# Unread matrix products added to TensorE's stream at four places of layer 1

## The edit

A function `keep_busy` issues products of the identity with 512 columns of `causal_row` (bf16) into a PSUM bank; nothing reads their result. It is called at four places: 16 products before the first batch is turned, 36 before the second, 4 behind each unit from number 6 to 23 (with the values of both batches copied out of `pM` first), and 20 behind the five units that follow `turn_m(0)`. `causal_row` is zero in the columns used.

```diff
@@ -773,6 +773,11 @@
+            def keep_busy(bank, count):
+
+                for i in range(count):
+                    nc.tensor.matmul(bank, identb[:, :], causal_row[:, 0:512], start=True, stop=True)
+
@@ -821,6 +826,9 @@
+            pe.wait_ge(sm["s_k1"], 11)
+            pe.wait_ge(sm["s_silu"], 2)
+            keep_busy(pT[:, 0, :], 16)
             turn_tokens(0)
             make_latents(0)
             make_q(0)
@@ -830,6 +838,8 @@
             pe.wait_ge(sm["s_bte"], 3)
             make_v(0)
+            pe.wait_ge(sm["s_lae"], 2)
+            keep_busy(pT[:, 0, :], 36)
             turn_tokens(1)
             make_latents(1)
             make_q(2)
@@ -958,10 +968,15 @@
                 if u == AFF0 + 9:
                     count_earlier()
+                if u == 6:
+                    pe.wait_ge(sm["s_v1e"], NC)
+                if u >= 6:
+                    keep_busy(pM[:, :], 4)
             turn_m(0)
             for u in range(NU, units_before(0)):
                 unit(u)
 
+            keep_busy(pM[:, :], 20)
             pe.wait_ge(sm["s_rkc"], 1)
             for n in range(NG * NSTEP + 2):
                 last_step = n >= NG * NSTEP
```

## The program it belongs to

```python
xn = _layernorm(x)                       # tokens are normalised
q = (x @ Wq + bq).reshape(B, T, H, D)
kv_latent = gelu(x @ Wkd + bkd)
lat = kv_latent[..., :L] + kv_latent[..., L:]
kv = lat @ Wku + bku
attn = einsum('bqhd,bkhd->bhqk', q, k) * scale
attn = softmax(where(causal, attn, -inf))    # needs each row's maximum
out = einsum('bhqk,bkhd->bqhd', attn, v) @ Wo + bo
...
eid = argmax(x @ centroids.T)            # one expert of 8 for each token
...
x = x + s * silu(ffn)
```

## The kernel as it stood

| | us |
|---|---|
| median of 3 runs | 591.21 |
| lowest, highest | 586.91, 594.67 |
| profiled execution: its time | 594.74 |
| profiled execution: its span | 592.9 |
| TensorE busy (matmul) | 492.3 (83%) |
| VectorE busy | 417.2 (70%) |
| ScalarE busy | 314.1 (53%) |
| GpSimd busy | 147.0 (25%) |

### One profiled run, no edit

One profiled execution on the slowest core, in us unless ns is written; L12 is line 12 of the kernel. 1 busy time (PEld: TensorE's weight loads), 2 busy tenths in 40 slices (PEclk: granted clock), 3 DMA queues, 4 the chain that ended last, 5 costly groups with the idle time before them and its releaser, 6 DMA issues. The chain is left out here.

```text
span 592.9 us, 10025 instructions
## 1 busy us (share of the span) xinstructions
PE 492.3 (83%) x3318; PEld 257.0 (43%) x3318; DVE 417.2 (70%) x1196; ACT 314.1 (53%) x624; POOL 147.0 (25%) x175
## 2 busy tenths in 40 slices
PE   3978899899960266856999999999999999999882
PEld 2546677644430122611233545445354454543331
DVE  7579945256640868998769888888878898884135
ACT  2434454465540374351366666766656667666673
POOL 3000005665773000011632012021020120211772
PEclk9989999999985576655679999999999999999996
DMA  4994199598335727940012003012030030000112
GB/s 125 249 136 50 39 283 282 146 275 210 34 32 128 173 108 217 312 141 12 31 46 80 28 14 100 10 41 78 13 91 25 13 101 9 19 10 9 28 40 76
DMA packets 100839, 56.56 MB, mean 95 GB/s; under 512 B 30314, under 2 KB 96132, under 8 KB 99588
## 3 DMA queue, kind: packets, MB, share of 16 engines
q1 hardware_dynamic: 95540, 50.67, 33.9%
q0 software_dynamic: 5248, 5.25, 5.2%
HBM read 40.58 MB, written 15.29 MB: 94 GB/s over the span
## 5 line engine op out<-in xcount | busy, mean ns | idle before, releaser
L1681 ACT ACTIVATE qk_mem<-pT 128x512 f32<-128x512 f32 (+3 forms) x320 | 146.5, 494 | 113.0 <-PE pT L885 109.9
L1377 DVE CUSTOM_DVE_ANT_0 pS<-pS,causal_row 128x640 f32<-128x640 f32 (+7 forms) x256 | 188.9, 780 | 19.0 <-PE pS L863 17.7
L863 PE MATMUL pS<-w1r 72*128 72x512 bf16 (+3 forms) x384 | 103.5, 362 | 7.5 <-DVE negm L1377 7.3
L885 PE MATMUL pT<-w1r 75*128 75x512 bf16 (+3 forms) x320 | 105.6, 344 | 4.7 <-ACT qk_mem L1681 1.8
L568 POOL TENSOR_SCALAR_AFFINE_SELECT qk_mem<-qk_mem 128x512 f32<-128x512 f32 x64 | 42.9, 670 | 217.5 <-ACT qk_mem L1681 192.4
L900 PE MATMUL pM<-qk_mem,xnT 128*32 128x512 f32 (+3 forms) x768 | 84.4, 511 | 7.2 <-DVE w2s L1453 4.1
L885 PEld LDWEIGHTS pT<-w1r 75*128 75x128 bf16 x320 | 33.1, 103 | 56.0 <-ACT qk_mem L1681 36.9
L863 PEld LDWEIGHTS pS<-w1r 72*128 72x128 bf16 x384 | 36.6, 106 | 38.0 <-DVE negm L1377 21.1
L517 POOL DMA_INDIRECT mem<-xn_rows,g_idx x24 | 23.3, 970 | 99.0 <-DVE s_idx L1228 86.2
L530 POOL DMA_INDIRECT acc_rows<-mem,s_idx x24 | 37.2, 1548 | 18.5 <-DVE mem L1267 9.5
L1377 DVE DVE_READ_ACCUMULATOR2_ANT negm<- 128x1 f32 x256 | 36.0, 141 | 0.0
(11 more groups left out here) (281 smaller groups left out, 744.4 us busy)
## 6 DMA issues: line engine op xcount, KB each, us to landing
w1r<-in_L_ffn_W_dram SPq DMA_DIRECT2D x24, 512.0 KB, 5.8
w1r<-q_scr SPq DMA_DIRECT2D x24, 192.0 KB
w1r<-k_scr SPq DMA_DIRECT2D x24, 192.0 KB
acc_rows<-mem SPq DMA_DIRECT2D x4, 1024.0 KB, 9.4
w1r<-acc_rows SPq DMA_DIRECT2D x16, 256.0 KB, 5.1
w2s<-in_L_ffn_W_dram SPq DMA_DIRECT2D x4, 768.0 KB, 13.0
mem<-in_L_ffn_w_dram SPq DMA_DIRECT2D x1, 2048.0 KB, 11.9
mem<-in_L_ffn_w_dram SPq DMA_DIRECT2D x8, 256.0 KB, 6.5
```

The costliest lines, as they stand in the source:

```text
L863: last = nc.tensor.matmul(pS[:, u % 2, at:at + w], stack(0, g)[0:KQ, h, qt * P:qt * P + P], stack(1, g)[0:KQ, h, k0:k0 + w], start=True, s ...
L885: nc.tensor.matmul(bank, stack(1, g)[0:KM, j, kt * P:kt * P + P], stack(0, g)[0:KM, j, q0:q0 + cols], start=True, stop=True).then_inc(sm[" ...
L1377: last = nc.vector.tensor_tensor_reduce(row, row, causal_row[:, S - keys:S], 1.0, -3.0e38, ALU.add, ALU.max, negm[:, j + h, qt:qt + 1])
L1681: nc.scalar.activation(pr1[:, n % 2, j, 0:cols], pT[:, j % 2, 0:cols], ACT.Exp, scale=SC1).then_inc(sm["s_e1"], 1)
```

## On the chip

Run time went up by 3.4%.

| | before | after |
|---|---|---|
| median us | 591.89 (4 runs) | 611.37 (4 runs) |
| lowest, highest | 586.91, 594.67 | 607.85, 614.76 |
| profiled execution, time | 594.74 | 614.76 |
| profiled execution, span | 592.9 | 613.0 |
| TensorE busy, us | 492.3 | 524.6 |

The ratio is 1.0338, 95% interval 1.0246 to 1.043: slower, by about 19.5 us. TensorE is busy 32.3 us longer, VectorE as long as before. Executions of one program differ, and the long ones have a low mean clock (the kernel before, run beside the experiments: 586.10 us at 0.909, 594.76 us at 0.899); both profiled executions are the longest of their kernel, so like is set against like.

A forecast was written before the change was run, and what follows sets the result against it. Where the change acts, it took the kernel as bound by a chain through all three engines, then VectorE, then TensorE. Terms +2, -1.5, +4, +1, +4 and a 9 to 11 us gain made about -1 us: 589.5 us, range 581 to 599.

The forecast's parts named there:

- Its own sum: Whole kernel: +2, -1.5, +4, +1 and +4 us, less a gain of 9 to 11, together about -1 us.
- the gain in the loop: Loop behind the maxima: about 22 us run at the low clock, and a higher clock gives back 9 to 11 us.
- the forecast's own two step times: Loop: one step takes 4.41 us at the low clock and 3.05 us at the high one.
- Units 6 to 11: Products behind these units: two or three pay 1.7 us each before the clock rises, later ones 0.4: +4 us.
- Units 12 to 23: Twelve later units: unit and products need about 1.2 us on TensorE against VectorE's 1.15: +1 us.
- The 20 products: Before the loop: they stand ahead of the first score and cost +4 us.
- The 52 products before the two turns: Before the turns: the 16 cost +2 us after half comes back by the clock; the 36 save -1.5 us.
- The saving of 2 us behind the 36: Before the second turn: the 36 fill an idle gap and save up to 2 us of slow work behind it.
- The way to the slower side: Units 6 to 23: clock does not rise, 18 units cost 2.5 us each, about 615 us; slower by over 2%: 0.12.

## Review

### Why the prediction was wrong

Forecast were 589.5 us, no change, in a range from 581 to 599; measured were 611.37 us against 591.89, 3.4% slower. (Its own sum, 591.21 less about 1 us, gives 590.2; for the 0.7 us between it names no cause.) The main cause: of the 144 added products the 72 behind units and the 20 before the loop stand in TensorE's order where the path mostly waits for TensorE, and their own time is lost ahead of the first score of the loop of steps: 9.46 us in units 6 to 11, 2.80 in units 12 to 23, 5.51 between the turning of the maxima and the first score. With the products cut to a quarter of their columns and nothing else changed these three fell to 1.78, 0.46 and 2.12 us. (A unit is one group of score matmuls and the row maxima that VectorE takes of it.) The higher clock that was to pay for them did not last in the loop. Of the some 22 us between the forecast sum and the five measured stretches the missing gain is about 11, and costs put too low are the rest.

- **"This gives back 9 to 11 us", the gain in the loop: the step that failed.** It took for granted that a clock raised by the products would stay up in the loop. From the first score to the seventh step the changed kernel took 33.13 us, the kernel before 31.90. The clock was at the high level when the loop began and fell at about 299 us, with TensorE busy 25.64 of the next 27.00 us. The size was too large as well. By the forecast's own two step times, 22 us at the low clock give back 6.8 (22 x (1 - 3.05/4.41)), not 9 to 11; and the step of 4.41 us was itself partly at the high clock, while one that was low throughout took 5.07 us. In the best execution seen, that of the change with the units' products from unit 12 on, the same steps took 25.06 us, 6.84 less than before.
- **Units 6 to 11, forecast +4, measured +9.46.** The forecast let two or three units pay 1.7 us each before the clock rose and the others 0.4, which by itself is 5.0 to 6.3 and not 4. All six paid the full price: the clock stayed at 0.50 from 245 to 271.4 us, though TensorE was busy 24.50 of 26.40 us. 24 products at about 0.43 us are 10.3 us, and 9.46 were lost. VectorE idled about 2 us before a unit's maxima, until TensorE's scores came. Two runs agree: with the units' products alone the stretch took 27.86 us, and with them starting at unit 12 it took 18.49, as before (18.51).
- **Units 12 to 23, forecast +1, measured +2.80.** Near in kind. At the high clock they cost nothing (18.13 us against 18.18 with the units' products alone), since TensorE has room beside VectorE (busy 14.65 of the 18.13 us); in the change the clock rose only at about 271.4 us, and the loss is that of the units before.
- **The 20 products, forecast +4, measured +5.51.** Right in kind; too small since the first ones ran at the low clock: the 20 took 6.02 us. Alone they cost 6.08.
- **The 52 products before the two turns, forecast +0.5, measured +2.36 in the profiled execution.** Alone they moved the time by a ratio of 1.0032 (0.9992 to 1.0072), which is no clear difference, and the stretch by 0.19 us. The saving of 2 us behind the 36 did not come in the changed kernel: between them and the turn TensorE idled 2.68 us, the clock was low again, and the turn took 2.14 us, no less than in the kernel before.
- **The way to the slower side was named, and got too small a chance.** The forecast said that the time is about 615 us if the clock does not rise under the products, and gave 12% to every outcome slower by over 2%. The clock rose late (at about 271 us) and fell again, and the profiled execution took 614.76 us. That the two numbers meet is in part luck: this way put some 24 us on 18 units, which lost 12.26; the rest came from the 20 products, the turns and the loop. The warning stood in the trace of the kernel before: from 290 to 303.5 us TensorE was busy all 13.50 us, at a granted clock of 0.50, so that being busy did not mean the high clock.

The 16 products ahead of the first turn began at 202.64 us, and the mean granted clock was 0.50 from 200 to 205 us and 0.82 in the next 5; in the kernel before it was 0.50 in both. The Trainium skill, in the section "What's actually happening" of the page "TensorE: Matmul & The Clock Gate", says that the default state is throttled and that activity releases the throttle. With these rows the trace agrees. Between the units it does not: the clock stayed at 0.50 for 26.40 us with TensorE busy 24.50 of them, and in the loop for 27.00 us with 25.64. There the measurement decides.

What stays open is why the clock is granted in the loop in some executions and not in others; the runs show the outcomes (25.06 to 34.74 us for the same seven steps) and what they are worth, not what chooses between them. For this reason the medians of the partial changes bear the account less well than the lengths of the stretches: without the 20 products the kernel still lost 19.49 us over the kernel before beside it, the whole change 19.48, though from the turning of the maxima to the first score it took 4.50 us and not 10.28; and with a quarter of the columns the median was 11.3 us above the kernel before beside it, though the profiled spans differ by 4.6.

### What to carry to other kernels

A product given to TensorE only to keep its clock up is paid in full wherever the next useful matmul waits behind it, and at the low clock it is paid double; put it only where the engine has measured idle time in front of a wait for another engine, and check the room at the low clock, not at the high one (here 1.66 us for four products against 0.86). Book no gain for the clock ahead of time: read from the trace of the changed kernel whether the busy stretch that was to gain did run at the high level. To find such a loss, cut both traces at the same events and subtract the lengths; and set a variant's median only against the kernel before that was run beside it.

### What the runs showed of the hardware that was not expected

- A nearly full TensorE does not by itself bring the clock back soon: 24.50 of 26.40 us busy at 0.50 (245 to 271.4 us), of these 18 us without a gap (246 to 264), and 25.64 of 27.00 at 0.50 (299 to 326). The low clock is real: the same four products took 1.87 us there and 1.03 at the high clock.
- Products whose moving operand is all zero did raise the clock: behind the 16 first ones, 5.66 us long and begun at 0.50, the tokens' turn took 1.04 us where it took 2.13 before; the 20 later ones were started at 0.50, and the matmuls behind them (from 294.85 us) ran at 1.00.
- Executions of one program lie up to 12.6 us apart, and the short ones have the higher mean granted clock: with the units' products starting at unit 12, 594.5 us at a mean clock of 0.940, and 600.3 to 607.1 us at 0.913 to 0.923. With the units' products alone seven executions took 592.9 to 597.2 us at 0.920 to 0.925 and three 604.1 to 605.6 at 0.903 and 0.904.
